# Attention outputs kept feature-major through DRAM, with a reordered first fill and a join in other pieces

## What was changed

Each group of four heads is stored as it is (feature-major) to a DRAM scratch `o_laid`. From there the 16 rows of sums come back as 128 x 64, are inverted once a batch on VectorE, are stored to `rsums_laid`, and come back spread over the features of each head; the 128 rows of features come back as `heads`. GpSimd multiplies the two into `o_T`, and the product with `Wo` is made one step later than before (batch s-2). The end of the attention is one step longer, and its pieces are spread over the mixture's first two steps. In the first fill the weights are loaded in another order and those of later layers after six more batches of `x`; the value bias is added after the statistics of coming batches; a table load of ScalarE comes early. One semaphore a layer is dropped (`hi_ok`).

```diff
     w_loads = [
-        (core.ident[:, :], dram["ident"]),
-        (w_hidden[:, :], dram["W_hidden"]), (w_qk[:, :], dram["W_qk"]),
-        (w_out[:, :, :], dram["W_out"].rearrange("(j p) d -> p j d", p=P)),
-        (keep[:, :], dram["keep"]), (inv_pos[:, :], dram["inv_pos"]),
+        (core.ident[:, :], dram["ident"]), (per_feature[:, :], dram["gau_vectors"]), (w_qk[:, :], dram["W_qk"]),
+        (w_hidden[:, :], dram["W_hidden"]),
         (b_value[:, :], dram["b_hidden"][0:HID].partition_broadcast(P)),
         (b_out[:, :], dram["b_out"].partition_broadcast(P)),
-        (per_feature[:, :], dram["gau_vectors"]),
+        (inv_pos[:, :], dram["inv_pos"]), (keep[:, :], dram["keep"]),
+        (w_out[:, :, :], dram["W_out"].rearrange("(j p) d -> p j d", p=P)),
     ]
...
-        core.load_weights(sp)
-        with sp.Fori(1, B // 2) as pair:
-            for u in range(2):
-                sp.wait_ge(x_in[u], 16 * pair)
-                load_x(2 * pair + u, u)
+        for b in range(2, B):
+            if b == B // 2:
+                core.load_weights(sp)
+            sp.wait_ge(x_in[b % 2], 16 * (b // 2))
+            load_x(b, b % 2)
...
-            if live(f):
-                dve.wait_ge(value_mm, f + 1)
-                upto(dve, value_ok, f)
-                for j in range(2):
-                    last = nc.vector.tensor_tensor(
-                        value_pre[:, 2 * j:2 * j + 2, :],
-                        ps[:, BK_VALUE + j, :].rearrange("p (t h) -> p t h", t=2),
-                        b_value[:, :].unsqueeze(1).broadcast_to([P, 2, HID]), ALU.add)
-                last.then_inc(value_pre_ok, 1)
+            if live(f) and live(s):
+                add_value_bias(f)
             if live(g):
                 dve.wait_ge(a_ok, g + 1)
                 take_moments(core, dve, ln_a, lambda t: a[:, gu, t, :], g)
+            if live(h) and s == -2:
+                take_input_moments(h, 1 - u)
...
-            if live(h):
-
-                dve.wait_ge(x_in[1 - u], 16 + 8 * (h - (1 - u)))
-                take_moments(core, dve, ln_x, lambda t: x[:, h, t, :], h)
+            if live(h) and s != -2:
+                take_input_moments(h, 1 - u)
+            if live(f) and not live(s):
+                dve.wait_ge(weights_in, W_IN)
+                add_value_bias(f)
+                nc.vector.tensor_copy(core.ident_bf[:, :], core.ident[:, :])
...
     def scalar(act):
+        act.wait_ge(ln_x.moments_done, 1)
+        nc.scalar.activation(warm[:, :], core.eps[:, 0:1], ACT.Silu)
         act.wait_ge(weights_in, W_IN)
...
-SHARED = ((0, "aT", 2), (1, "q", 2), (3, "natural_late", -1), (4, "top_late", 0), (5, "oT", -1), (6, "k", 2),
-          (8, "natural_0", 0), (11, "out", -1), (13, "natural_1", 0), (14, "top_early", 1), (16, "v", 1),
-          (18, "natural_2", 0))
+SHARED = ((0, "aT", 2), (1, "q", 2), (4, "top_late", 0), (6, "k", 2), (9, "out", -2), (14, "top_early", 1),
+          (16, "v", 1))
...
+                def store_group(b, group):
+
+                    sp.wait_ge(oT_ok, GROUPS * b + group + 1)
+                    if group == 0 and b >= 2:
+                        sp.wait_ge(sums_in, 16 * (b - 1))
+                        sp.wait_ge(scale_in, 32 * (b - 1))
+                    sp.dma_start(o_laid[b % 2, group * GH:(group + 1) * GH].rearrange("h c n -> (h c) n"),
+                                 oT[:, :]).then_inc(group_out, 16)
+
+                def load_heads(b):
+
+                    sp.wait_ge(group_out, 16 * GROUPS * (b + 1))
+                    upto(sp, rsums_ok, b)
+                    sp.dma_start(sums[:, :], o_laid[b % 2, :, DH, :]).then_inc(sums_in, 16)
+                    upto(sp, o_T_ok, b)
+                    sp.dma_start(heads[:, :], o_laid[b % 2, :, 0:DH, :]).then_inc(scale_in, 16)
+
+                def store_rsums(b):
+
+                    sp.wait_ge(rsums_ok, b + 1)
+                    upto(sp, scale_in, 32 * b)
+                    sp.dma_start(rsums_laid.rearrange("h (k j) -> (h k) j", k=DH), rsums[:, :]).then_inc(rsums_out, 16)
+
+                def load_scale(b):
+
+                    sp.wait_ge(rsums_out, 16 * (b + 1))
+                    upto(sp, o_T_ok, b)
+                    sp.dma_start(scale[:, :], rsums_laid.unsqueeze(1).broadcast_to([NH, DH, N])).then_inc(scale_in, 16)
+
                 def step(s, u, slots=range(SLOTS)):
-                    g, m = s + 2, s + 1
+                    g, m, p = s + 2, s + 1, s - 1
                     if live(g):
                         turn(g, 0)
+                    if live(p):
+                        store_group(p, 3)
                     if live(s):
                         load_top_row(s, 1, u)
+                    if live(p):
+                        load_heads(p)
                     if live(g):
                         turn(g, 1)
+                        lay_out(g, 0, 0, u)
+                    if live(p):
+                        store_rsums(p)
+                    if live(s):
+                        store_group(s, 0)
                     if live(g):
-                        for part in range(PARTS):
+                        for part in range(1, PARTS):
                             lay_out(g, 0, part, u)
                         lay_out(g, 1, 0, u)
...
                         load_stacks(g, 0, 0, u)
+                    if live(p):
+                        load_scale(p)
+                    if live(s):
+                        store_group(s, 1)
+                    if live(g):
                         lay_out(g, 1, 1, u)
                         lay_out(g, 1, 2, u)
                         load_stacks(g, 0, 1, u)
                     if live(m):
                         load_top_row(m, 0, 1 - u)
+                    if live(s):
+                        store_group(s, 2)
...
-                def normal_group(b, group):
-
-                    k = GROUPS * b + group
-                    dve.wait_ge(natural_mm, k + 1)
-                    heads = shared.rearrange("p (t h c) -> p t h c", t=T, h=GH)
-                    nc.vector.reciprocal(o_rsum[:, :, :], heads[:, :, :, DH]).then_inc(rsum_ok, 1)
-                    dve.wait_ge(rsum_ok, k + 1)
-                    if group == 0:
-                        upto(dve, o_T_mm, b)
-                    nc.vector.tensor_tensor(o[:, :, group * GH:group * GH + GH, :], heads[:, :, :, 0:DH],
-                                            o_rsum[:, :, :].unsqueeze(3).broadcast_to([P, T, GH, DH]),
-                                            ALU.mult).then_inc(o_ok, 1)
+                def invert_sums(b):
+
+                    dve.wait_ge(sums_in, 16 * (b + 1))
+                    upto(dve, rsums_out, 16 * b)
+                    nc.vector.reciprocal(rsums[:, :], sums[:, :]).then_inc(rsums_ok, 1)
...
-                        if live(p) and n == 3:
-                            normal_group(p, 3)
-                        for group, slot in enumerate((8, 13, 18)):
-                            if live(s) and n == slot:
-                                normal_group(s, group)
+                        if live(p) and n == 8:
+                            invert_sums(p)
...
+                def scale_heads(b):
+
+                    pool.wait_ge(scale_in, 32 * (b + 1))
+                    upto(pool, out_mm, b)
+                    nc.gpsimd.tensor_tensor(o_T[:, :], heads[:, :], scale[:, :], ALU.mult).then_inc(o_T_ok, 1)
...
+                        if live(p) and n == 16:
+                            scale_heads(p)
...
-                        if live(p) and n == 5:
-                            act.wait_ge(o_T_mm, p + 1)
-                            upto(act, out_mm, p)
-                            nc.scalar.copy(o_T[:, :], shared).then_inc(o_T_ok, 1)
...
-                def natural(b, group):
-
-                    pe.wait_ge(oT_ok, GROUPS * b + group + 1)
-                    for t in range(T):
-                        last = nc.tensor.transpose(shared_td[:, t, :], oT[:, t * P:t * P + P], core.ident[:, :])
-                    last.then_inc(natural_mm, 1)
...
-                finish_attention(step, *moe.tensor(pe), (0, 3, 5, 11, SLOTS))
+                finish_attention(step, *moe.tensor(pe), ((B, 0, 3), (B, 3, 20), (B + 1, 0, 20)))
```

More of the change, by code:

```diff
@@ L294, in gated_attention @@
     weights_in = L.sem("weights_in")
+    warm = L.sb("warm", [P, 1])
     x_in = [L.sem("x_in_even"), L.sem("x_in_odd")]
@@ L342, in vector, with add_value_bias, take_input_moments @@
         nc.vector.memset(core.minus_one[:, :], -1.0)
+        def add_value_bias(f):
+            dve.wait_ge(value_mm, f + 1)
+            upto(dve, value_ok, f)
+            for j in range(2):
+                last = nc.vector.tensor_tensor(
+                    value_pre[:, 2 * j:2 * j + 2, :],
+                    ps[:, BK_VALUE + j, :].rearrange("p (t h) -> p t h", t=2),
+                    b_value[:, :].unsqueeze(1).broadcast_to([P, 2, HID]), ALU.add)
+            last.then_inc(value_pre_ok, 1)
+        def take_input_moments(h, u):
```

(97 more changed lines are left out.)

52 lines of the change are left out of this document (25 added, 27 removed).

## The computation

```python
q, k, v = (split_heads(x @ W.T) for W in (Wq, Wk, Wv))   # 16 heads of 8
q, k = _apply_rope(q), _apply_rope(k)
scores = einsum('bhtd,bhsd->bhts', q, k) / sqrt(8)
scores = where(causal, -inf, scores)
attn = softmax(scores, axis=-1)
out = einsum('bhts,bhsd->bhtd', attn, v)
out = out.transpose(0, 2, 1, 3).reshape(B, T, 128)
return out @ Wo.T
```

## Where the time went without the edit

| | before |
|---|---|
| median of 3 runs | 1378.29 us |
| profiled execution, its own time | 1380.14 us |
| its span in the trace | 1378.4 us |
| TensorE busy | 1270.8 us (92%) |
| VectorE busy | 1118.8 us (81%) |
| ScalarE busy | 832.7 us (60%) |
| GpSimd busy | 643.2 us (47%) |
| largest DMA queue | 17.7% of 16 engines |
| chain that ended last | PE 74%, DVE 12%, issue 5%, DMA 3%, ACT 3%, POOL 2% |

### Profiler output for the unedited kernel

One profiled execution on the slowest core, in us unless ns is written; L12 is line 12 of the kernel. 1 busy time (PEld: TensorE's weight loads), 2 busy tenths in 40 slices (PEclk: granted clock), 3 DMA queues, 4 the chain that ended last, 5 costly groups with the idle time before them and its releaser, 6 DMA issues.

```text
span 1378.4 us, 30075 instructions
## 1 busy us (share of the span) xinstructions
PE 1270.8 (92%) x10564; PEld 776.3 (56%) x10596; DVE 1118.8 (81%) x3149; ACT 832.7 (60%) x1540; POOL 643.2 (47%) x954
## 2 busy tenths in 40 slices
PE   4989989887789999999999999998899999999997
PEld 2666656664544555554544545443567666666674
DVE  5899998767878999999989989987677777777763
ACT  3444445465358888888878878886354453444443
POOL 3444545566645666666656656545123222222211
PEclk9999999999879999999999999999999999999999
DMA  6000000003223333333333333300000000000000
GB/s 198 24 1 1 1 1 1 3 9 108 74 54 97 109 109 109 106 109 108 109 109 110 110 109 109 102 3 2 1 8 17 9 8 17 9 10 14 9 16 16
DMA packets 61303, 73.03 MB, mean 53 GB/s; under 512 B 5540, under 2 KB 50020, under 8 KB 61156
## 3 DMA queue, kind: packets, MB, share of 16 engines
q1 hardware_dynamic: 61156, 71.13, 17.7%
HBM read 32.77 MB, written 29.36 MB: 45 GB/s over the span
## 4 chain that ended last, share of the span: by engine, by line
PE 74%; DVE 12%; issue 5%; DMA 3%; ACT 3%; POOL 2%; SPq 1%; DVEq 0%; POOLq 0%; ACTq 0%
PE ps L1277 10%; PE ps L1223 7%; PE ps L526 5%; PE ps L1845 4%; PE ps L1879 4%; PE ps L1869 4%; PE ps L1779 4%; PE ps L1889 4%; PE ps L1237 4%; DVE att_stacks L266 3%; PE ps L1792 3%; DMA att_prep<-att_prep 3%; PE ps L503 2%; PE ps L1350 2%; PE ps L1308 2%
## 5 line engine op out<-in xcount | busy, mean ns | idle before, releaser
L1137 ACT ACTIVATE att_e<-ps 128x512 f32<-128x512 f32 x640 | 349.0, 602 | 59.7 <-PE ps L1223 55.7
L1089 POOL TENSOR_SCALAR_AFFINE_SELECT att_e<-att_e 128x512 f32<-128x512 f32 (+1 forms) x320 | 174.7, 547 | 198.6 <-ACT att_e L1137 186.1
L1223 PE MATMUL ps<-att_stacks 50*128 50x384 bf16 (+3 forms) x1024 | 214.5, 305 | 14.8 <-ACT att_e L1137 11.9
L1237 PE MATMUL ps<-att_stacks 48*128 48x384 bf16 (+3 forms) x1024 | 209.5, 305 | 8.1 <-DVE att_top L952 3.9
L1277 PE MATMUL ps<-att_e,att_v 128*32 128x256 f32 (+2 forms) x2560 | 207.6, 397 | 2.0 <-issue 0.4
L949 DVE TENSOR_REDUCE att_top<-ps 128x2 f32<-128x1024 f32 x128 | 155.2, 1215 | 25.9 <-PE ps L1257 24.2
L1223 PEld LDWEIGHTS ps<-att_stacks 50*128 50x128 bf16 x1024 | 70.0, 95 | 163.8 <-issue 76.5
L951 DVE TENSOR_REDUCE att_top<-ps 128x2 f32<-128x768 f32 x128 | 121.7, 951 | 12.4 <-PE ps L1257 10.8
L1479 DVE TENSOR_REDUCE moe_top<-ps 128x1 f32<-128x512 f32 x128 | 84.5, 681 | 11.7 <-PE ps L1772 7.3
L1257 PEld LDWEIGHTS ps<-att_future_bf 64*128 64x128 bf16 x1280 | 73.9, 96 | 23.4 <-issue 1.4
L1257 PE MATMUL ps<-att_future_bf 64*128 64x128 bf16 (+1 forms) x1280 | 83.1, 206 | 0.0
(11 more groups left out here) (204 smaller groups left out, 2905.2 us busy)
## 6 DMA issues: line engine op xcount, KB each, us to landing
att_stacks<-att_laid_out SPq DMA_DIRECT2D x128, 192.0 KB
att_laid_out<-att_prep SPq DMA_DIRECT2D x32, 384.0 KB, 2.9
att_prep<-att_prep SPq DMA_DIRECT2D x64, 128.0 KB, 2.4
att_laid_out<-att_prep SPq DMA_DIRECT2D x32, 256.0 KB, 2.9
x<-in_x SPq DMA_DIRECT2D x16, 256.0 KB, 2.9
att_laid_out<-att_prep SPq DMA_DIRECT2D x32, 128.0 KB, 2.7
out<-x SPq DMA_DIRECT2D x16, 256.0 KB, 2.3
att_stacks<-att_top_row SPq DMA_DIRECT2D x64, 8.0 KB
```

Source lines behind the costliest of these rows:

```text
L1089: nc.gpsimd.affine_select(blocks, blocks, pattern, ALU.is_ge, 0.0, 0, -1).then_inc(causal_ok, 1)
L1137: nc.scalar.activation(e[:, j, i * N:i * N + N], ps[:, BK_SCORE + i, :], ACT.Exp, scale=DH ** -0.5).then_inc(exp_ok, 1)
L1223: last = nc.tensor.matmul(ps[:, BK_SCORE + i, c:c + N - tile * P], k_stack[rows, u, pair, tile * P:tile * P + P], q_stack[rows, u, pair, t ...
L1237: nc.tensor.matmul(top_bank(n, i)[:, c:c + (qt + 1) * P], q_stack[rows, u, head // 2, qt * P:qt * P + P], k_stack[rows, u, head // 2, 0:(q ...
```

## Measured

Change in run time: -0.67%.

The kernel after the change took 1372.03 us, the median of 19 runs (1358.91 to 1380.91), against 1380.38 us for the kernel before in the same comparisons: a ratio of 0.9933, 95% interval 0.9916 to 0.9951. So it is faster, by 0.7% or some 9 us, where 35 us were forecast; the time lies outside the predicted range. The profiled execution of it was a slow one, the slowest of the 19 (1380.91 us, at the lowest granted clock, 0.959 where their median was 0.968), so its stretches overstate the loss in the attention by up to 9 us; where that matters, timed runs decide.

What follows compares the result with a forecast made beforehand. VectorE and TensorE together were taken to bound the steady attention. From 1378.3 us: 31 off for the steps, 2 added for contention, 5 off for the fill, 1 off for the join, giving 1343 us; 1326 to 1362 in 8 of 10 cases.

Steps and rivals of the forecast that it cites:

- The direction: Whole kernel: faster by over 0.2% with chance 0.88, within 0.2% 0.03, slower 0.09.
- the mechanism in the steps: Attention: work taken from both VectorE and TensorE shortens fifteen batch steps by 2.1 us each, 31 us.
- the fill: First fill, ahead of the attention: reordering around VectorE's idle time, the bias and ScalarE's table loads gives about 5 us.
- the join: End of the attention: smoother pieces may give 3 us, less some for a whole extra step of drain: 1 us.
- The new reciprocal: Attention, VectorE: one reciprocal of 64 elements a row comes back in each batch, estimated at 0.3 us.
- goes to queues and to GpSimd, which have room: Attention: added transfers and one GpSimd product more a batch cost 2 us in all for contention.
- The rival that the clock falls merely because TensorE has less to do: Attention, from the follow-ups: less TensorE work lowers its clock by itself, kernel within 8 us of 1372 us; no chance given.
- the extra step of drain: Join: a whole added step at the attention's end takes back some of 3 us, leaving 1 us.
- The way to the other side: Attention: the one in-order queue holds back coming stacks some 4 us in fifteen steps, 60 us, kernel near 1400 us.

## Review

### Why the prediction was wrong

**The direction was right, and so was the mechanism in the steps, but the measured gain did not come from them.** The forecast was that VectorE and TensorE bind the attention together, and that taking the outputs' transposes, reciprocals and products from both would shorten each batch step by 2.1 us. At full clock and without a late transfer a step fell from 34.5 to 33.3 us, and to 32.7 us once ScalarE's copy of the old outputs had moved by a slot: 1.2 and 1.8 us. The new reciprocal was guessed at 0.3 us and took 0.54. So this term was too large for the kernel as it was changed, by some 0.9 us in each of fifteen steps, but not wrong in kind. In the kernel as it was changed the late data below took it all back: the parts ahead of the attention and behind it gained 10.2 us, while the attention took 10.8 us more in the profiled execution, which was itself 9 us slower than the median. By this estimate the attention took about as long as before, and the 9 us of gain are those of the fill and the join, which were to give 6 of 35. That the sign came out right is thus partly luck.

**The step that failed was that the added work "goes to queues and to GpSimd, which have room", at 2 us in all.** This is the main cause of the small gain, 18 of the 29 us between the forecast of 1343 and the measured 1372: the load of the scales and the store of the second head group, 256 KB each, stood in the one transfer queue right ahead of the last key rows of a coming batch. These landed 3.8 us after their issue instead of 1.7, the stacks and top rows behind them went out later, and TensorE waited for them at the first slot of twelve of thirteen steps, 22.8 us in all, where the kernel before waited 0.6. With the same bytes moved behind the stacks and top rows in the queue, the kernel took 1353.5 us instead of 1372.0, so their place in the queue cost about 18 us, the half clock behind these waits included. Without any of the outputs' traffic it took 1353.4, with an eighth of the bytes at the old place 1350.0: neither the total of bytes nor the number of transfers mattered, only bytes ahead of what TensorE waits for next. The mean share of the DMA engines (0.37 between 540 and 600 us before the change, 0.53 after it) said that there was room on average, and nothing about this order. GpSimd did have room: its product stayed in all these versions.

On this point the Trainium skill ("DMA: Bandwidth & Descriptors", section "Queues, rings and completion order") says that on each DMA engine descriptors are consumed in ring order; the traces agree, with 3.8 against 1.7 us for the same rows behind and without the two transfers.

**How much room the queue had.** From the issue of the last top row to the end of the step the old kernel had 4.1 us, the changed one 1.7, and TensorE waited mostly where there were about 3 us or less. Most of the margin went to the late rows: without the outputs' traffic, in steps as short as the changed ones, it was still 3.5 us. Two transfers of the same size added to the old kernel at the same place delayed the key rows by 0.9 us and not 2.1, and cost 5 us (a ratio of 1.0033). That the shorter steps made the same delay dearer is possible, but was not shown.

**The prediction had no term for TensorE's clock.** Behind a wait of 2.24 us at the first slot the granted clock stood at 0.50 (1.2 GHz), and eight products with `v` took 1.51 us instead of 0.85. Over the attention the clock was 0.95 after the change, about 50 us of 499 at half clock, against 0.99 before. The rival that the clock falls merely because TensorE has less to do is refuted: with the transfers moved in the queue, the copy on ScalarE one slot later and every byte kept, TensorE had the same matmuls as after the change (5,586 recorded against 5,582) and the clock was 0.99. In the profiled execution of the change all 13 falls to half clock between 426 and 925 us stand at a wait of TensorE's matmuls: seven at a first slot, where they waited 1.8 to 2.9 us for transfers, and six at slots 11 to 13, where they had waited 1.3 to 2.2 us for exponentials. Not every such wait is followed by a fall: with both changes made, one of 1.86 us for a top row left the clock at 1.00.
**A second wait grew in the new order, and the forecast did not see it.** The copy of the product with `Wo` had moved to the slot in which ScalarE also casts the keys and waits for GpSimd. TensorE waits for the exponentials behind them. It did so in the kernel before too, 8.5 us in all; after the change it was 13.3 us, up to 2.15 us at once and with half clock behind it, and 20.5 us when only the order of the queue was put right. With that copy one slot later the kernel went from 1350.0 to 1342.1 us (on the version with an eighth of the bytes), and together with the reordered queue, all bytes moved, from 1353.5 to 1342.9 us, where the wait was 13.7 us. So the copy's place cost some 8 to 10 us, but the repeats leave its size uncertain, and which part of this is the wait and which the clock was not separated.

**Fill and join.** The fill was to give 5 us and the join 1 us. The part ahead of the attention gained 3.9 us and the part behind its last exponential 6.3 us, each read from one execution before and one after; at the join TensorE was busy 49.34 of 50 us instead of 44.12. The part ahead varies: in the six profiled executions with the new fill the first exponential started at 384.4 to 389.6 us, against 393.5 before, so its 5 us fit. The join was worth more than forecast, and the extra step of drain did not eat it.

**The way to the other side** that was named, stacks held back in the one queue, was the right mechanism, with 60 us guessed; the waits themselves came to 1.75 us a step, not 4, and the whole cost to about 18 us. It should have been in the sum, as a likely cost, and not only among the risks.

### What to carry to other kernels

Before transfers are added to a queue that works in order, look up what stands behind them and when it is needed: the spare time from its issue to its use decides, not the mean share of the DMA engines. Where data of two kinds share a queue, issue first what the busiest engine waits for next. When work leaves TensorE, look for the waits that stay, since each may also cost clock: a short wait can be paid again in the matmuls behind it.

### What was not expected of the hardware

A wait of 2.24 us before the first matmul of a step was followed by a granted clock of 0.50 from 642.7 to 646.0 us. How much half clock an execution got differed with the same instructions: the four timed runs of the version without the outputs' traffic had mean granted clocks from 0.967 to 0.978, and took 1358.7 to 1347.9 us in the same order. The 19 runs of the changed kernel spread over 22 us, the 19 of the kernel before over 10. In the changed kernel the time goes with the clock, from 1380.9 us at 0.959 to 1358.9 us at 0.977 (a correlation of -0.87); why one execution falls to half clock more often than another was not shown.
